# The order of side work in a CIN tower kernel: layer-0 tiles, grams, turned x and layer 2 at other places of a quad

## The edit

Four tables of slots get other values, and VectorE's list in `quad` is put in another order. Layer-0 tiles stand behind slots 1, 6, 11, ..., 31; grams behind 3, 8, 13, 18; x is turned behind slot 5; layer 2 stands behind slots 20 to 39, two matmuls each (one behind the last). ScalarE's copy of x moves to slot 6 and that of the layer-0 output to slot 32, as both follow from the tables. On VectorE the last pair product (tile 6) moves from block 2 to block 1, and `split_v` moves in block 3 from behind the first step of the sums to behind the scaling of group 4 and the last step.

```diff
@@ -53,10 +53,10 @@
 
 
 
-L0_AT = {14: 0, 16: 1, 18: 2, 20: 3, 22: 4, 24: 5, 28: 6}
-GRAM_AT = {2: 0, 5: 1, 8: 2, 12: 3}
-TURN_X_AT = 10
-LAYER2_AT = {15 + 2 * n: range(3 * n, 3 * n + 3) for n in range(F // 3)}
+L0_AT = {1 + 5 * n: n for n in range(TILES)}
+GRAM_AT = {3: 0, 8: 1, 13: 2, 18: 3}
+TURN_X_AT = 5
+LAYER2_AT = {20 + n: range(2 * n, min(2 * n + 2, F)) for n in range(20)}
 
 
 def leaf(i):
@@ -608,24 +608,23 @@
                 for c in range(QBLOCKS):
                     before = (q, c - 1) if c else (q - 1, QBLOCKS - 1)
                     sums = c > 0 or n > 0
-                    first = n == 0 or (n == 1 and c == 0)
                     if sums:
                         add(*before, 0)
-                    if c == 3 and ahead > 0:
-                        split_v(q + 1, 1 - par)
-                    if sums:
                         add(*before, 1)
                         add(*before, 2)
                     scale(q, par, c, 4)
                     if sums:
                         add(*before, 3)
-                        add(*before, 4, first)
-                    if c < 3 and ahead > 0:
+                        add(*before, 4, n == 0 or (n == 1 and c == 0))
+                    if c < 2 and ahead > 0:
                         product(q + 1, 1 - par, 2 * c + 2)
-                        if c < 2:
-                            product(q + 1, 1 - par, 2 * c + 3)
+                        product(q + 1, 1 - par, 2 * c + 3)
+                    if c == 1 and ahead > 0:
+                        product(q + 1, 1 - par, 6)
                     if c == 2:
                         diagonal(q, par, n == 0)
+                    if c == 3 and ahead > 0:
+                        split_v(q + 1, 1 - par)
                     if c == 3 and ahead > 1:
                         product(q + 2, par, 0)
                         product(q + 2, par, 1)
```

## The program it belongs to

```python
def _cin_forward(x, weights, biases):      # x: 1024 x 39 x 16
    x0 = xk = x
    for idx, s in enumerate([128, 128, 128]):
        w = weights[idx].reshape(39, fk, s)
        out = einsum('bid,bjd,ijs->bsd', x0, xk, w) + biases[idx][None, :, None]
        outs.append(out); xk = out
    return sum(concatenate(outs[1:], axis=1), axis=-1)
h = relu(concatenate([z, dense_ctx], axis=1) @ W_top1 + b_top1)
h = relu(h @ W_top2 + b_top2)
y = h @ W_top3
```

## Baseline

| | |
|---|---|
| median of 3 runs | 1406.49 us (1403.73 to 1408.94) |
| profiled execution: own time, span | 1408.65 us, 1406.5 us |
| granted TensorE clock, mean | 0.996 |
| PE (TensorE matmul) busy | 1296.5 us, 92% |
| ACT (ScalarE) busy | 1146.9 us, 82% |
| DVE (VectorE) busy | 1099.8 us, 78% |
| POOL (GpSimd) busy | 472.5 us, 34% |
| chain that ended last | PE 59%, ACT 23%, DVE 8%, issue 7% |

### One profiled run, no edit

One profiled execution on the slowest core, in us unless ns is written; L12 is line 12 of the kernel. 1 busy time (PEld: TensorE's weight loads), 2 busy tenths in 40 slices (PEclk: granted clock), 3 DMA queues, 4 the chain that ended last, 5 costly groups with the idle time before them and its releaser, 6 DMA issues.

```text
span 1406.5 us, 22673 instructions
## 1 busy us (share of the span) xinstructions
PE 1296.5 (92%) x5072; PEld 929.0 (66%) x5072; DVE 1099.8 (78%) x1957; ACT 1146.9 (82%) x4186; POOL 472.5 (34%) x386
## 2 busy tenths in 40 slices
PE   1899999999999999999999999999999999999898
PEld 0566666766676666666686666666677666666653
DVE  3588988888768888888858888898867898888810
ACT  1699888988778988889858889999868999898912
POOL 7775433333432333444421444443313440000000
PEclk9999999999999999999999999999999999999999
DMA  5632222222112222222112222212221211211000
GB/s 172 160 81 53 57 56 63 64 64 64 41 28 62 64 64 63 53 56 52 49 47 63 55 56 53 53 50 57 61 63 38 52 51 55 59 57 33 1 1 0
DMA packets 60217, 79.86 MB, mean 57 GB/s; under 512 B 12859, under 2 KB 25936, under 8 KB 60156
## 3 DMA queue, kind: packets, MB, share of 16 engines
q1 hardware_dynamic: 46504, 72.91, 18.0%
q0 software_dynamic: 11264, 2.70, 2.4%
q10 hardware_dynamic: 2388, 3.60, 0.8%
HBM read 74.00 MB, written 5.12 MB: 56 GB/s over the span
## 4 chain that ended last, share of the span: by engine, by line
PE 59%; ACT 23%; DVE 8%; issue 7%; POOL 1%; DMA 1%; ACTq 0%; SPq 0%; DVEq 0%
ACT m L464 21%; PE pv L302 12%; PE pt L318 11%; PE pt L320 11%; PE pt L319 11%; PE px L339 5%; PE pg L328 5%; DVE m L593 5%; DVE m L574 3%; ACT g L471 1%; PE px L294 1%; PE pt L415 1%; POOL looked L270 1%; PE pt L351 1%; PE pt L353 1%
## 5 line engine op out<-in xcount | busy, mean ns | idle before, releaser
L464 ACT ACTIVATE m<-pt,x 128x128 f32<-128x128 f32 x3968 | 1085.6, 477 | 163.5 <-PE pt L320 154.4
L318 PE MATMUL pt<-w1h,vh 128*128 128x512 f32 (+1 forms) x1280 | 631.0, 493 | 34.0 <-DVE m L574 32.1
L270 POOL DMA_INDIRECT looked<-tables_dram,idx_now x330 | 432.3, 1310 | 674.3 <-DMA xt_dram<-looked 579.5
L593 DVE TENSOR_TENSOR m<-m 128x2048 f32<-128x2048 f32 (+3 forms) x512 | 591.7, 1156 | 13.2
L320 PE MATMUL pt<-w1h,vl 128*128 128x512 f32 (+1 forms) x1280 | 499.6, 390 | 0.0
L319 PE MATMUL pt<-w1l,vh 128*128 128x512 f32 (+1 forms) x1280 | 499.0, 390 | 0.0
L574 DVE SCALAR_TENSOR_TENSOR m<-pt,x,m 128x128 f32<-128x128 f32 x1024 | 287.5, 344 | 182.5 <-PE pt L320 180.7
L318 PEld LDWEIGHTS pt<-w1h,vh 128*128 128x128 f32 x1280 | 241.0, 188 | 151.7 <-issue 56.7
L319 PEld LDWEIGHTS pt<-w1l,vh 128*128 128x128 f32 x1280 | 242.2, 189 | 99.7 <-issue 52.2
L320 PEld LDWEIGHTS pt<-w1h,vl 128*128 128x128 f32 x1280 | 240.9, 188 | 51.6
L302 PE MATMUL pv<-pairs,w 117*128 117x512 f32 x448 | 231.1, 599 | 4.7 <-DVE pairs L557 4.7
(11 more groups left out here) (38 smaller groups left out, 169.6 us busy)
## 6 DMA issues: line engine op xcount, KB each, us to landing
pairs<-xt_dram SPq DMA_DIRECT2D x224, 234.0 KB
fields<-xt_dram SPq DMA_DIRECT2D x32, 234.0 KB
looked<-tables_dram,idx_now POOLq DMA_INDIRECT x330
xt_dram<-looked SPq DMA_DIRECT2D x64, 53.6 KB
xrow<-xt_dram SPq DMA_DIRECT2D x32, 78.0 KB
xt_dram<-looked SPq DMA_DIRECT2D x32, 48.8 KB
pairs<-wt_dram SPq DMA_DIRECT2D x2, 512.0 KB, 4.8
w<-w_dram ACTq DMA_DIRECT2D x1, 409.5 KB
```

What stands on the lines that cost most here:

```text
L270: nc.gpsimd.indirect_dma_start(out=looked[:, par, n, :], out_offset=None, in_=t["tables"], in_offset=bass.IndirectOffsetOnAxis(ap=rows[:, ...
L318: pe.matmul(out, vh[:, par, pts], w1h[:, cols], start=True, stop=False)
L464: ins = nc.scalar.activation(m[:, c % 2, leaf(i), :], pt[:, n % BANKS, k * S:(k + 1) * S], ACT.Copy, scale=x[:, par, c, i:i + 1])
L593: nc.vector.tensor_tensor(out, a, e, ALU.add).then_inc(summed, 1)
```

## Expected

The prediction took PE as nearest its limit, with ACT and DVE close. From 1406.5 us it took 40 us of gram waits and 9 us of bank waits, giving 1357 us, 8 times in 10 within 1337 to 1392 us.

## Timing with the edit

New time over old: 0.9563, so faster.

The kernel after takes 1344.65 us (median of 4 runs, 1344.23 to 1346.7), against 1405.37 us for the kernel before beside it: a ratio of 0.9563, with a 95% interval of 0.9544 to 0.9583. The profiled execution spans 1344.5 us where that of before spans 1406.5 us, 62.0 us less, with the granted clock at 0.994 of full speed (0.996 before). The same 22,673 instructions run, and the PE clock is no part of it.

What follows compares the result with a forecast made beforehand.

Steps and rivals of the forecast that it cites:

- the gram waits: PE's waits at grams for ACT's copy and VectorE's sums: five groups apart, grams should lose nearly all of 40 us.
- what bounds the kernel: In the steady part PE is nearest its limit, busy 36.9 us of a 39.0 us quad; ACT 34.8, DVE 33.5.
- the layer-0 tiles' density: Seven layer-0 tiles within fifteen groups make PE the slow engine there, while ACT and DVE run dry; no separate size.
- the bank waits: Posts waiting for VectorE's only bank: tiles between grams reduce ACT's lag, sums start sooner; 8 to 10 of 32 us go.
- the price of a wait: Across PE's gram and bank waits, the sum subtracted 40 and 9 us from 1406.5 us.
- The rival: Next quad's first post waits for late split_v: 1.5 us in 31 quads, 46 us; 1445 us; slower by over 0.5%: 0.08.
- bank waits doubled: Part of the slower case: posts' waits for VectorE's bank add 32 us, against 40 us won.
- three products in one block: VectorE, 33.5 us busy of about 37.5, has less slack with three products and split in one block; no separate size.

## Looking back

### Why the time fell, and where the prediction was right and wrong

The kernel went from 1405.37 to 1344.65 us because PE (TensorE), the engine nearest its limit, hardly waits any more: its listed waits of four kinds fell from 74.0 us (28.2 and 11.9 for grams, which wait for ScalarE's copy of the gram before and for VectorE's sums; 32.1 for the one PSUM bank that VectorE frees; 1.8 for `split_v`, the low part of the layer-0 output) to 17.7 us (1.9, 0, 2.3 and 13.5), and a quad from 39.0 to 36.8 us. The runs, each with a part of the change:

| kernel | time, us | gram waits | bank waits | split waits |
|---|---|---|---|---|
| before | 1405 to 1407 | 40.1 | 32.1 | 1.8 |
| grams five slots apart, layer 2 behind them | 1363.2 | 1.9 | 33.2 | 1.8 |
| tiles three slots apart, nothing else | 1404.7 | 35.9 | 34.6 | 1.8 |
| VectorE's new list alone | 1411.5 | 35.4 | 18.2 | 16.1 |
| grams and list, tiles clustered | 1369.5 | 1.9 | 17.8 | 16.1 |
| grams and tiles, VectorE's old list | 1373.0 | 1.9 | 42.3 | 1.8 |
| tiles and list, grams three apart | 1362.1 | 11.4 | 2.5 | 13.3 |
| after, all of it | 1344.65 | 1.9 | 2.3 | 13.5 |

Turned x stays in the rows of tiles and list and of tiles three slots apart; otherwise it moves with the tiles. Layer 2 always moves with the grams and wasn't tried by itself, but it runs in few quads, and the quads measured here hold none of it. The main cause is the gram waits: spacing the grams five slots apart, with layer 2 behind them, wins 44 of the 61 us by itself (1407.1 to 1363.2 us). The second is the pair of tiles and VectorE's list. On top of the moved grams neither helps alone (the list costs 6 us, the tiles with the old list 10 us), and together they win 18.5 us. The parts don't add up, because spread tiles also remove most of the gram waits: tiles and list without the grams win 45 us too, and the grams moved on top of them only 17.5 us more.

**Right: what bounds the kernel.** The prediction took PE as the bound, 36.9 us busy of a 39.0 us quad, and its waits as all there is to win. In the kernel after it is busy for 296.64 of 300 us in the middle of the run, with the same instructions.

**Right: the gram waits.** It said that nearly all of the 40 us would go as grams stood five slots apart. The grams alone, moved, brought 40.1 to 1.9 us. It also named the layer-0 tiles' density as a source of the waits; with the tiles three slots apart and nothing else changed the kernel took 1404.7 us, no less than before.

**Wrong: the bank waits, in size and in reason.** The step was that tiles between the grams would make ScalarE lag less, VectorE's sums start sooner, and 8 to 10 of the 32 us of bank waits go. They went from 32.1 to 2.3 us; with the new waits for `split_v` the two together fell from 33.9 to 15.8 us, so 18 us net. And the reason does not hold: in the last block of a quad, where the wait stood, VectorE's sums start 1.36 us behind the block's first post before and 1.42 us after, so not sooner, and right behind VectorE's own scaling of group 9, not released by ScalarE. With grams and tiles moved and VectorE's old list the bank waits even grew, to 42.3 us. The wait came from the order of VectorE's list, where `split_v` stood ahead of the scaling of group 4, which frees PE's bank. Moving it alone turns one wait of 0.95 us per quad into two of about 0.42 and 0.64 us: the bank is then free 6.7 us behind slot 30, and PE comes for it after 6.15 us. With a tile behind slot 31 PE comes after 7.0 us and finds it free. The tile at 31 wasn't moved by itself; its share is read from these times.

**Mis-sized: the price of a wait.** The sum took a wait at its listed length: 40 + 9 = 49 us, 1357 us. Each wait cost more. With the grams alone moved, a bank wait is listed with 0.96 us, but the starts on its two sides are 1.29 us apart where 0.17 us is the pace of that group, and the next step is 0.34 instead of 0.24 us: 1.22 us lost, 0.26 us more than listed. Over the gram and bank waits of the kernel before, 95 behind the start of the run, 69.7 us are listed and 94.0 us are lost, again 0.26 us more for each. Counted waits of these kinds fell from 97 to 31, and 66 times 0.26 us is 17 us that no line of waits shows. With the listed 74.0 - 17.7 = 56.3 us and 6.1 us more waiting for pair products this makes 67 us against the 62.0 us by which the profiled span fell. Four more waits of posts in the kernel after, listed without a releaser (1.4 us, and 0.26 us more for each), take 2.4 us of the difference; the other 3 us weren't traced. The Trainium skill, Perfetto Trace Analysis, section Tensor Engine Instruction (MATMUL, LD_WEIGHTS), says that the profiler estimates the end of a matmul and doesn't observe it. By that a gap behind a matmul is best read from start to start; the 0.26 us here agree with that. TensorE: Matmul & The Clock Gate, of the same skill, section Step-by-step: what each phase is for, says that in a stream the drain of one matmul overlaps the fill of the next, and that an isolated one can't hide its drain. By that rule the loss would lie in the gap ahead of the first matmul; 0.10 us of it lies here in the step behind that matmul, and no run shows what makes it.

**The rival came true in small.** The prediction's way to the other side was that the next quad's first post would wait for `split_v`, some 1.5 us in each quad. It does wait, once per quad, for 0.44 to 0.53 us (13.5 us in 25 waits), and this is nearly all that is left. It put bank waits doubled beside that; the opposite held (32.1 to 2.3 us), since the scaling of group 4 profits from the same move. It also feared that three products in one block would leave VectorE less slack; the kernel after has three listed bank waits in its whole span, and none from 500 to 600 us.

### What to carry to other kernels

List the waits of the bounding engine by line and ask of each which instruction of the other engine's in-order list stands ahead of the one that frees the buffer; then compare when that buffer comes free with when the bounding engine comes for it, both from one common start. Here the list alone freed the bank 0.5 us sooner and still too late. Side work and the list that feeds it have to move together: here each half alone, beside the moved grams, cost 6 to 10 us and both together won 18.5 us. And count the waits as well as their length, the ones too short for the list too, as each cost TensorE about a quarter of a microsecond more than it showed.

### What was not expected of the hardware

A wait of TensorE cost about 0.26 us above the idle time that the profile lists, of which about 0.16 us is that a matmul is listed as 0.33 to 0.40 us long where the next one of a stream starts after 0.17 to 0.23 us, and about 0.10 us lies in the step behind the first matmul (0.34 us to the next start instead of 0.24 us), although the granted clock stayed at 1.00 in the stretch; it was the same behind waits of 0.44, 0.53 and 0.96 us.
